# Expert rows turned by transposing DMA transfers into a ring of four-tile buffers, in place of TensorE turns and VectorE casts

## The chip, the cores and the metric

One core of one Trainium2 chip runs the whole kernel. The metric is the device time of one execution in microseconds. The kernel before takes 602.44 us (median of 3 runs, 602.22 to 602.79).

## The reference

The input `x` has 4 sequences of 512 tokens with 256 numbers each, 2048 tokens in all. Cut to what matters:

```
xn  = layernorm(x)
s   = recurrent_attention_and_mlp(xn)          # gated linear attention, then a gated MLP
logits = xn @ router_w.T + expert_bias         # 16 experts
top_w, top_idx = top_k(softmax(logits), 4)     # 4 experts per token, weights scaled to sum 1
for each of its 4 experts e:                   # I = 224 hidden numbers
    out_e = (silu(xn @ gate[e]) * (xn @ up[e])) @ down[e]
y   = sum over the 4 experts of top_w[e] * out_e
out = x + s * silu(y)
```

## The kernel before

**Stages.** Up to about 85 us the kernel normalizes the tokens, splits them into two fp16 halves (a high part and the low rest), turns them and projects them. Up to about 360 us it runs attention, MLP and routing; SyncE loads the experts' gate and up weights on the way. From about 363 to 573 us it runs the experts, which is the loop that this change is about. Then two accumulators in DRAM are read back, combined and written out.

**Rows in DRAM.** `rows_scratch` (`rows_dram`, L82) is a table in DRAM with one row for each pair of token and expert, sorted by expert and padded to 80 tiles of 128 rows. Padding rows are zero. A row holds 256 fp32 words that are really 512 fp16 numbers (256 high parts, then 256 low parts), then a scale, the token's number and 16 expert weights: `ROW = D + 2 + E` = 274 words (L61). ScalarE's queue zeroes the table with 16 transfers in the projection stage (`zero`, L604 to L607). GpSimd fills it with 64 indirect DMAs (`scatter`, L518) while attention runs, from the SBUF tensor `rows` (L199).

**The expert loop.** 80 tiles run in 5 groups of `UN` = 16. For tile u:

- SyncE loads its 128 rows, 137 KB, into slot u of `X` (`load_rows`, L438). Group 0 is loaded ahead of the loop. Later rows wait on the semaphore `y_slots`, which GpSimd raises each time it starts to send out a tile (L452).
- TensorE turns the rows with four matmuls against an fp16 identity into a PSUM bank (`transpose_rows`, L1214), two tiles ahead. VectorE casts that bank to fp16 in `xT`, a buffer of two tiles (`rows_out`, L1014).
- TensorE multiplies by the expert's gate and up weights, six matmuls of 448 columns (`gate_up`, L1304).
- ScalarE applies silu (`tile_silu`, L739) and VectorE multiplies (`hidden`, L1105), both with the scale out of `X`. TensorE turns the result (`transpose_hidden`, L1312), ScalarE copies it to SBUF (`tile_rest`, L746), TensorE multiplies by the down weights (`down`, L1319), and ScalarE scales by the expert's weight out of `X` into `y`, a ring of 16 tiles (`tile_out`, L753).
- GpSimd adds the tile to an accumulator in DRAM with one indirect DMA of 128 rows of 1 KB (`add_out`, L549). There are two accumulators, `y_scratch0` and `y_scratch1`, for even and odd tiles. A tile waits until the last DMA into its own accumulator has landed:

```
wait(pool, y_out[u % 2], g * (16 * UN // 2) + 16 * (u // 2))
```

**Order.** Each engine has its own instruction stream, written out by hand. In the loop TensorE issues, for each u: turn of the rows of tile u+2, gate/up of u+1, turn of the hidden values of u, down of u-1 (`tiles`, L1326). ScalarE issues silu of u+1, the copy of u, the output of u-1 (L762). VectorE issues the cast of u+2 and the multiply of u+1 (L1111). Ahead of the loop the first two tiles' rows are turned within the last MLP product (L1223). SyncE's queue then holds, in order: the 16 row loads of group 0, the down weights in two parts (L434), the residual input, and the row loads of the loop.

Of the kernel before, what the change touches and what calls it, by code (L numbers as in the profile page):

```python
# [39 lines left out]
def build_block(nc, x, Wq, Wk, Wkg1, Wkg2, bkg2, Wv, Wg, bg, Wo, ln1_w, ln2_w, W1, W3, W2,  # L40
# [20 lines left out]
    ROW = D + 2 + E  # L61
# [24 lines left out]
    with ExitStack() as ctx:  # L86
# [57 lines left out]
        zrow_f = sb("zrow", [P, 2 * P + 32], F32, att)  # L144
# [21 lines left out]
        def rsb(name, shape=(P, NT, E), dt=F32):  # L166
# [54 lines left out]

        X = sb("X", [P, UN, ROW], F32)
        X16 = X[:, :, :].bitcast(F16)
        sb("fill2", [P, KC * T + KC * D - UN * ROW], F32)

        xT = sb("xT", [P, 2, 2, KC, P], F16)
# [26 lines left out]
            row_dve row_rstd an2_ready tpn_ready an2hi_ready an2lo_ready gu_ready sg_ready hf_ready w2_ready xc_ready y_zero ew_ready ewh_ready wd_in xt_ready xe_ready eg_ready sl_ready  # L253
# [3 lines left out]
        x_in = [sem(f"row_in{i}") for i in range(UN)]  # L257
# [108 lines left out]
        def _(sp):  # L366
# [71 lines left out]
            def load_rows(g, u):  # L438
                sp.dma_start(X[:, u, :], rows_dram[bass.ds((g * UN + u) * P, P), :]).then_inc(x_in[u], 16)
# [3 lines left out]
            for u in range(UN):  # L443
                load_rows(0, u)
# [13 lines left out]
            for c in range(PIECES):  # L458
                for i, dst in enumerate((ysum, ysum2)):
                    sp.dma_start(dst[c].rearrange("p (t d) -> p t d", t=TPP),  # L460
                                 y_dram[i].rearrange("(t p) d -> p t d", p=P)[:, c * TPP:(c + 1) * TPP, :])\
                        .then_inc(x_in[c], 16)
# [8 lines left out]
        def _(pool):  # L471
# [4 lines left out]
                           channel_multiplier=1).then_inc(s["zero_row"], 1)  # L476
            step(nc.gpsimd.iota(rows[:, :, TOKEN_C:TOKEN_C + 1].bitcast(U32), pattern=[[P, NT], [0, 1]], base=0,
# [71 lines left out]
            def add_out(g, u):  # L549
# [4 lines left out]
                    y_dram[u % 2], bass.IndirectOffsetOnAxis(ap=X[:, u, TOKEN_C:TOKEN_C + 1].bitcast(U32), axis=0),  # L554
# [15 lines left out]
        def _(act):  # L570
# [168 lines left out]
            def tile_silu(g, u):  # L739
                t = g * UN  # L740
                act.wait_ge(s["eg_ready"], t + (u + 3))
                act.wait_ge(s["hm_ready"], t + (u + 1))
                nc.scalar.activation(sl[:, u % 2, :], M[u % 2][:, 0:I], ACT.Silu, scale=X[:, u, SCALE_C:SCALE_C + 1])\  # L743
                    .then_inc(s["sl_ready"], 1)
# [8 lines left out]
            def tile_out(g, u):  # L753
# [5 lines left out]
                nc.scalar.activation(y[:, u, :], sum_ps[:, u % 2, 0:D], ACT.Copy, scale=X[:, u, bass.ds(e + WEIGHT_C, 1)])\  # L759
# [28 lines left out]
        def _(dve):  # L788
# [169 lines left out]
            step(nc.vector.tensor_tensor(rows[:, :, WEIGHT_C:ROW], wgt[:, :, :], un(sm[:, :]), ALU.mult))  # L958
# [52 lines left out]

# [362 lines left out]
```

## Time and profile before

| | |
|---|---|
| median of 3 runs | 602.44 us |
| the profiled execution | 603.41 us |
| its span, first to last instruction | 601.7 us |
| TensorE busy over the span | 460.3 us, 77% |
| VectorE busy | 380.9 us, 63% |
| ScalarE busy | 203.2 us, 34% |
| GpSimd busy | 308.2 us, 51% |
| DMA bytes | 90.42 MB, mean 150 GB/s |

The profile is one execution. A busy share is an average over stages that have different limits, so the stage that is changed has to be read by itself. The chain of waits follows back, from the last instruction, what released each step. A DMA issued by GpSimd shows twice: as 1.55 us of GpSimd's time, in which its descriptors are made, and as a landing, counted from the start of the issue. For the DMA queues, q0 is GpSimd's, q1 is SyncE's and q10 is ScalarE's; their share is the time that packets took, as a share of the 16 DMA engines together, so packets of two queues that overlap on one engine count twice.

### The profile page before, as it was taken

The page shows a single profiled execution, that of the slowest core. Times are in us where ns is not written, and L with a number is a line of the kernel's source. Part 1 is how long each engine was busy: PE and PEld are TensorE (multiplying, and loading weights), DVE is VectorE, ACT ScalarE, POOL GpSimd, SP SyncE. Part 2 cuts the span into 40 slices and gives each one's busy share as a digit, 9 for nine tenths or more (in the row PEclk, how much of TensorE's full clock was granted, in tenths as well). Part 3 has the DMA queues.
Part 4 walks back from the last instruction along what each step waited for, and adds up shares of the span by engine and source line. Part 5 has one row for each costly group of instructions (what it writes and reads, how often), then busy time and mean ns, then how long its engine had stood idle before and what let it go on. Part 6 is the DMA issues. An engine that isn't in the chain of part 4 may idle for free.

```text
span 601.7 us, 9618 instructions
## 1 busy us (share of the span) xinstructions
PE 460.3 (77%) x2362; PEld 275.4 (46%) x2363; DVE 380.9 (63%) x620; ACT 203.2 (34%) x435; POOL 308.2 (51%) x250
## 2 busy tenths in 40 slices
PE   0159961666666979989989998999999999999400
PEld 0124430222232446536636465776767767677200
DVE  5981339999988998998385554444444444444155
ACT  0325541012012313311354433544545445444221
POOL 3591002355766846857670002666666656665625
PEclk9988995866677999989999999999999999999855
DMA  8308993336664524523397945676667657764484
GB/s 273 85 20 265 294 333 115 103 90 190 234 211 127 177 87 128 157 95 101 100 371 240 257 91 152 109 113 108 114 103 111 112 101 109 109 96 50 56 273 150
DMA packets 78616, 90.42 MB, mean 150 GB/s; under 512 B 7704, under 2 KB 66808, under 8 KB 78584
## 3 DMA queue, kind: packets, MB, share of 16 engines
q1 hardware_dynamic: 47584, 54.82, 31.5%
q0 software_dynamic: 14592, 19.47, 19.9%
q10 hardware_dynamic: 16408, 15.73, 8.6%
q8 instruction: 16, 0.26, 0.2%
q14 instruction: 16, 0.13, 0.1%
HBM read 50.66 MB, written 39.34 MB: 150 GB/s over the span
## 4 chain that ended last, share of the span: by engine, by line
PE 48%; DVE 28%; DMA 8%; issue 8%; ACT 3%; POOL 2%; SPq 1%; ACTq 1%; POOLq 0%; DVEq 0%
PE mm_ps L313 28%; PE sum_ps L313 11%; DVE st L898 6%; DVE kv L887 4%; DMA vrep<-v_scratch 3%; PE turn_ps L1218 3%; PE mm_ps L1316 3%; DVE rows L852 2%; DMA y_scratch<-y,X 2%; DMA wa_raw<-in_L_attn_Wg_dram 2%; DVE ghead L1055 1%; DVE w_gu L1125 1%; PE sum_ps L1210 1%; POOL qs L531 1%; DVE h_mlp L1026 1%
## 5 line engine op out<-in xcount | busy, mean ns | idle before, releaser
L553 POOL DMA_INDIRECT y_scratch<-y,X x80 | 124.4, 1555 | 130.4 <-ACT y L759 79.1
L531 POOL TENSOR_TENSOR qs<-st,q_sb 128x1024 f32<-128x1024 f32 x32 | 75.5, 2362 | 110.7 <-DVE st L898 57.0
L1210 PE MATMUL sum_ps<-qs,sumk 128*128 128x512 f32 x128 | 80.4, 763 | 34.6 <-POOL qs L531 34.6
L313 PE MATMUL mm_ps<-w_gu,xT 128*128 x480 | 103.9, 353 | 1.8 <-DVEq L1103 1.5
L1108 DVE SCALAR_TENSOR_TENSOR h<-mm_ps,X,sl 128x224 f32<-128x224 f32 x80 | 36.0, 450 | 77.6 <-ACT sl L743 77.6
L313 PE MATMUL sum_ps<-wd,hT 112*128 x320 | 82.3, 380 | 0.0
L898 DVE TENSOR_TENSOR_SCAN st<-sum_ps,kv 128x512 f32<-128x512 f32 x64 | 75.4, 1209 | 0.8
L1018 DVE CAST xT<-turn_ps 128x512 f16<-128x512 f32 x80 | 55.2, 691 | 31.0 <-PE turn_ps L1218 31.0
L520 POOL DMA_INDIRECT rows_scratch<-rows,slot_u x64 | 65.1, 1017 | 16.1 <-issue 15.3
L313 PE MATMUL mm_ps<-an2T,w 128*128 128x512 f16 x264 | 62.5, 391 | 7.8 <-DVE h_mlp L1026 7.0
L1210 PEld LDWEIGHTS sum_ps<-qs,sumk 128*128 128x128 f32 x128 | 27.6, 232 | 74.2 <-POOL qs L531 50.4
L743 ACT ACTIVATE sl<-mm_ps,X 128x224 f32<-128x224 f32 x80 | 35.8, 448 | 66.9 <-PE mm_ps L313 66.9
L313 PEld LDWEIGHTS mm_ps<-w_gu,xT 128*128 128x128 f16 x480 | 43.7, 98 | 32.0 <-issue 2.7
L313 PEld LDWEIGHTS sum_ps<-wd,hT 112*128 112x128 f32 x320 | 54.3, 190 | 4.6 <-issue 0.2
L759 ACT ACTIVATE y<-sum_ps,X 128x256 f32<-128x256 f32 x80 | 38.0, 474 | 44.8 <-PE sum_ps L313 43.6
L313 PE MATMUL mm_ps<-w,h_mlp 128*128 128x256 f32 x192 | 47.6, 393 | 1.0 <-DVE h_mlp L1026 1.0
L313 PEld LDWEIGHTS mm_ps<-an2T,w 128*128 128x128 f16 x264 | 26.3, 101 | 44.2 <-issue 9.5
L313 PE MATMUL mm_ps<-anT,w_a 128*128 (+1 forms) x168 | 41.7, 398 | 0.9 <-ACT anT L611 0.9
L313 PEld LDWEIGHTS mm_ps<-w,h_mlp 128*128 128x128 f32 x192 | 34.0, 189 | 13.7 <-issue 9.2
L887 DVE TENSOR_TENSOR kv<-vrep,mm_ps 128x1024 f32<-128x1024 f32 x32 | 38.8, 1211 | 1.6 <-DMA vrep<-v_scratch 1.0
L1218 PE MATMUL turn_ps<-ident,X 128*128 128x128 f16 x320 | 30.9, 219 | 2.5 <-issue 2.3
L1218 PEld LDWEIGHTS turn_ps<-ident,X 128*128 128x128 f16 x320 | 24.2, 97 | 15.1 <-issue 4.5
(170 smaller groups left out, 520.8 us busy)
## 6 DMA issues: line engine op xcount, KB each, us to landing
vrep<-v_scratch SPq DMA_DIRECT2D x64, 256.0 KB
rows_scratch<-zrow ACTq DMA_DIRECT2D x16, 685.0 KB, 6.8
X<-rows_scratch SPq DMA_DIRECT2D x80, 137.0 KB, 2.6
w_gu<-y_scratch SPq DMA_DIRECT2D x16, 256.0 KB, 6.1
y_scratch<-zrow ACTq DMA_DIRECT2D x6, 640.0 KB, 6.8
w_gu<-in_L_ffn_gate_proj_dram SPq DMA_DIRECT2D x16, 224.0 KB, 6.3
w_gu<-in_L_ffn_up_proj_dram SPq DMA_DIRECT2D x16, 224.0 KB, 6.6
wd<-in_L_ffn_down_proj_dram SPq DMA_DIRECT2D x1, 3136.0 KB, 17.4
```

Of the source, the lines that this page charges most:

```text
L313: last = nc.tensor.matmul(out_ap, lhsT, rhs, start=(n == 0), stop=(n == len(pairs) - 1))
L520: nc.gpsimd.indirect_dma_start(rows_dram, bass.IndirectOffsetOnAxis(ap=slot_u[:, j, t:t + 1], axis=0), rows[:, t, :], None).then_inc(s["sc ...
L531: nc.gpsimd.tensor_tensor(qs[:, u % 2, :, :], st[:, u % 2, :, :], pair_bc(q_sb[:, TOK(a)]), ALU.mult).then_inc(s["qs_ready"], 1)
L553: nc.gpsimd.indirect_dma_start(y_dram[u % 2], bass.IndirectOffsetOnAxis(ap=X[:, u, TOKEN_C:TOKEN_C + 1].bitcast(U32), axis=0), y[:, u, :], ...
L743: nc.scalar.activation(sl[:, u % 2, :], M[u % 2][:, 0:I], ACT.Silu, scale=X[:, u, SCALE_C:SCALE_C + 1])\
L759: nc.scalar.activation(y[:, u, :], sum_ps[:, u % 2, 0:D], ACT.Copy, scale=X[:, u, bass.ds(e + WEIGHT_C, 1)])\
L887: nc.vector.tensor_tensor(kv[:, r, :, :], vrep[:, r, :, :], pair_bc(K_BANK), ALU.mult).then_inc(s["kv_ready"], 1)
L898: nc.vector.tensor_tensor_scan(st[:, r, j, :], A_BANK, kv[:, r, j, :], 0.0, ALU.mult, ALU.add).then_inc(s["st_ready"], 1)
L1018: nc.vector.tensor_copy(xT[:, u % 2, :, :, :].rearrange("p a c n -> p (a c n)"), PS[u % 2]).then_inc(s["xe_ready"], 1)
L1108: nc.vector.scalar_tensor_tensor(out=h[:, u % 2, :], in0=M[u % 2][:, I:2 * I], scalar=X[:, u, SCALE_C:SCALE_C + 1], in1=sl[:, u % 2, :], o ...
L1210: last = nc.tensor.matmul(O0, sumk[:, off:off + P], qs[:, u % 2, j, :], start=(dd == 0), stop=(dd == DH - 1))
L1218: last = nc.tensor.matmul(PS[u % 2][:, n * P:(n + 1) * P], X16[:, u, n * P:(n + 1) * P], ident16[:, :], start=True, stop=True)
```

## The change

- The rows grow from 274 to 288 words (`ROW = D + 32`); the 14 new words are zeroed by one more GpSimd memset at the start, and the 16 zeroing transfers write 720 KB each, not 685.
- SyncE no longer loads `X`. For every four tiles it issues one transposing DMA (`load_turned`) that reads 512 rows by 512 fp16 numbers from DRAM and writes them turned into one of 4 slots of the ring `xT` (each slot [128, 4, 512] fp16), and one plain DMA (`load_meta`) that brings the 18 words of scale, token and weights of 512 rows, 72 bytes each, into `meta`.
- In the loop the turned load waits until the gate/up products of the four tiles that held the slot are done (`eg_ready`); the load of `meta` waits on `y_slots`.
- TensorE's four turning matmuls and VectorE's cast per tile are gone, with the two tiles turned ahead of the loop. `gate_up` waits for the turned load every fourth tile, `tile_silu` for `meta`.
- The final sums wait on semaphores of their own.

```diff
-    ROW = D + 2 + E
+    META = 2 + E
+    ROW = D + 32
...
-        X = sb("X", [P, UN, ROW], F32)
-        X16 = X[:, :, :].bitcast(F16)
-        sb("fill2", [P, KC * T + KC * D - UN * ROW], F32)
-
-        xT = sb("xT", [P, 2, 2, KC, P], F16)
+        SUB = 4
+        RING = UN // SUB
+        xT = sb("xT", [P, RING, 2 * KC, SUB * P], F16)
+        meta = sb("meta", [P, UN, META], F32)
...
-            def load_rows(g, u):
-                sp.dma_start(X[:, u, :], rows_dram[bass.ds((g * UN + u) * P, P), :]).then_inc(x_in[u], 16)
+            row_halves = rows_dram.bitcast(F16)
+
+            def load_turned(g, r):
+                sp.dma_start_transpose(xT[:, r, :, :], row_halves[bass.ds((g * UN + r * SUB) * P, SUB * P), 0:2 * D])\
+                    .then_inc(xt_in[r], 16)
+
+            def load_meta(g, r):
+                sp.dma_start(meta[:, r * SUB:(r + 1) * SUB, :],
+                             rows_dram[bass.ds((g * UN + r * SUB) * P, SUB * P), D:D + META].rearrange("(t p) c -> p t c", p=P))\
+                    .then_inc(meta_in[r], 16)
...
-            for u in range(UN):
-                load_rows(0, u)
+            for r in range(RING):
+                load_turned(0, r)
+                load_meta(0, r)
             load_down(0, E - 2)
...
             with sp.Fori(1, GROUPS) as g:
-                for u in range(UN):
-                    sp.wait_ge(s["y_slots"], g * UN + (u + 3))
-                    load_rows(g, u)
+                for r in range(RING):
+                    sp.wait_ge(s["eg_ready"], (g - 1) * UN + (r * SUB + SUB + 2))
+                    load_turned(g, r)
+                    sp.wait_ge(s["y_slots"], g * UN + (r * SUB + SUB + 2))
+                    load_meta(g, r)
...
+            step(nc.gpsimd.memset(rows[:, :, D + META:ROW], 0.0))
...
             def tile_silu(g, u):
                 t = g * UN
+                if u % SUB == 0:
+                    act.wait_ge(meta_in[u // SUB], 16 * (g + 1))
...
-            def rows_out(g, u):
-
-                dve.wait_ge(s["xt_ready"], g * UN + (u + 1))
-                wait(dve, s["eg_ready"], g * UN + (u + 1) if not (isinstance(g, int) and g == 0 and u < 2) else 0)
-                nc.vector.tensor_copy(xT[:, u % 2, :, :, :].rearrange("p a c n -> p (a c n)"), PS[u % 2]).then_inc(s["xe_ready"], 1)
...
-            def transpose_rows(g, u):
-                pe.wait_ge(x_in[u], 16 * (g + 1))
-                pe.wait_ge(s["xe_ready"], g * UN + (u + 1))
-                for n in range(2 * KC):
-                    last = nc.tensor.matmul(PS[u % 2][:, n * P:(n + 1) * P], X16[:, u, n * P:(n + 1) * P], ident16[:, :],
-                                            start=True, stop=True)
-                last.then_inc(s["xt_ready"], 1)
...
             def gate_up(g, u, e):
                 pe.wait_ge(s["ew_ready"], e + 1)
-                pe.wait_ge(s["xe_ready"], g * UN + (u + 3))
+                if u % SUB == 0:
+                    pe.wait_ge(xt_in[u // SUB], 16 * (g + 1))
                 pe.wait_ge(s["hm_ready"], g * UN + (u + 1))
                 triple(pe, M[u % 2][:, 0:2 * I],
-                       [(xT[:, u % 2, hl, kc, :], w_gu[:, bass.ds(e, 1), wl, kc, :].rearrange("p a n -> p (a n)"))
+                       [(xT[:, u // SUB, hl * KC + kc, u % SUB * P:(u % SUB + 1) * P], w_gu[:, bass.ds(e, 1), wl, kc, :].rearrange("p a n -> p (a n)"))
```

The readers of scale, token and weights (`tile_silu`, `tile_out`, `hidden`, `add_out`) take them from `meta` in place of `X`, and the calls of `rows_out` and `transpose_rows` are taken out.

## Rows read from the trace of the kernel before

**Rows 1.** Windows: length, busy time (instructions) of PE, PEld, DVE, ACT, POOL; PEclk, DMA share, GB/s.

```profile
370.00:556.00 186.00, 183.98 (x1196) 129.58 (x1194) 85.42 (x150) 89.60 (x225) 115.11 (x74) 1.00 0.65 101
```

**Rows 2.** Instruction groups, 370 to 556 us: busy us, mean ns, idle before, releasers.

```profile
L553 POOL DMA_INDIRECT y_scratch<-y,X x74 | 115.1, 1556 | 125.1 <-ACT y L759 77.3 <-DMA y_scratch<-y,X 33.0 <-issue 14.8
...
L1018 DVE CAST xT<-turn_ps 128x512 f16<-128x512 f32 x75 | 51.9, 692 | 30.2 <-PE turn_ps L1218 30.2
...
L1218 PE MATMUL turn_ps<-ident,X 128*128 128x128 f16 x296 | 28.7, 219 | 1.7 <-issue 1.6
```

**Rows 3.** Chain of waits within the loop: start us, us, what.

```profile
374.53 0.22 PE turn_ps L1218 x4
...
376.97 0.23 PE turn_ps L1218 x4
```

**Rows 4.** Chain of waits across the first group boundary.

```profile
404.08 1.14 PE mm_ps L313 x6
...
407.31 1.31 PE mm_ps L313 x6
```

**Rows 5.** Timeline of POOL, the sends of finished tiles: start, duration, idle before.

```profile
371.13 1.62 POOL L553 DMA_INDIRECT y_scratch<-y,X  x1 [55.68 <-ACT y L759]
...
407.81 1.55 POOL L553 DMA_INDIRECT y_scratch<-y,X  x1 [0.35 <-issue]
411.61 1.55 POOL L553 DMA_INDIRECT y_scratch<-y,X  x1 [2.24 <-DMA y_scratch<-y,X]
...
437.15 1.57 POOL L553 DMA_INDIRECT y_scratch<-y,X  x1 [2.40 <-issue]
...
466.23 1.55 POOL L553 DMA_INDIRECT y_scratch<-y,X  x1 [1.12 <-DMA y_scratch<-y,X]
...
546.79 1.55 POOL L553 DMA_INDIRECT y_scratch<-y,X  x1 [0.30 <-issue]
...
551.35 1.55 POOL L553 DMA_INDIRECT y_scratch<-y,X  x1 [0.31 <-issue]
554.10 1.55 POOL L553 DMA_INDIRECT y_scratch<-y,X  x1 [1.19 <-DMA y_scratch<-y,X]
557.89 1.55 POOL L553 DMA_INDIRECT y_scratch<-y,X  x1 [2.24 <-DMA y_scratch<-y,X]
...
568.71 1.55 POOL L553 DMA_INDIRECT y_scratch<-y,X  x1 [0.32 <-issue]
```

**Rows 6.** DMA queues, 370 to 550 us: packets, MB, share; issues: KB, us to landing.

```profile
q0 software_dynamic: 10213, 9.31, 46.8%
q1 hardware_dynamic: 9256, 9.02, 18.5%
...
y_scratch<-y,X POOLq DMA_INDIRECT x72, 3.9
```

**Rows 7.** DMA totals, 328 to 334 us, when only row loads run.

```profile
DMA packets 1507, 1.47 MB, mean 246 GB/s; under 512 B 163, under 2 KB 1507, under 8 KB 1507
```

**Rows 8.** DMA totals, 299 to 322 us, when expert weights are loaded.

```profile
DMA packets 8215, 8.34 MB, mean 363 GB/s; under 512 B 669, under 2 KB 7766, under 8 KB 8214
```

**Rows 9.** DMA queue q10, 5.5 to 9 us, tiny transfers of constants.

```profile
q10 hardware_dynamic: 569, 0.02, 10.1%
```

**Rows 10.** Timeline ahead of the loop, and SyncE's row loads in it.

```profile
327.23 7.46 SPq L439 DMA_DIRECT2D X<-rows_scratch  x16
...
334.73 13.82 SPq L435 DMA_DIRECT2D wd<-in_L_ffn_down_proj_dram  x2
...
349.61 12.00 PE L313 MATMUL mm_ps<-w,h_mlp 128*128 128x256 f32 x48 [0.96 <-DVE h_mlp L1026]
...
375.48 158.07 SPq L439 DMA_DIRECT2D X<-rows_scratch  x64
```

**Rows 11.** The page's DMA issues: count, KB each, us to landing.

```profile
wd<-in_L_ffn_down_proj_dram SPq DMA_DIRECT2D x1, 3136.0 KB, 17.4
```

**Rows 12.** Chain of waits in the projection stage.

```profile
82.65 3.72 ACTq L606
```

More of the change, by code:

```diff
@@ L142, in build_block @@
         qs = sb("qs", [P, 2, 2, L], F32, att)
[L144 removed]
+        zrow_f = sb("zrow", [P, ROW], F32, att)
         zrow = zrow_f[:, 0:ROW]
@@ L256, in build_block @@
         y_out = [s["y_out0"], s["y_out1"]]
-        x_in = [sem(f"row_in{i}") for i in range(UN)]
+        xt_in = [sem(f"xt_in{i}") for i in range(RING)]
+        meta_in = [sem(f"meta_in{i}") for i in range(RING)]
+        sum_in = [sem(f"sum_in{i}") for i in range(NT // 2)]
         raw_in = [sem(f"raw_in{i}") for i in range(E // 2)]
@@ L553, in add_out @@
                 nc.gpsimd.indirect_dma_start(
-                    y_dram[u % 2], bass.IndirectOffsetOnAxis(ap=X[:, u, TOKEN_C:TOKEN_C + 1].bitcast(U32), axis=0),
+                    y_dram[u % 2], bass.IndirectOffsetOnAxis(ap=meta[:, u, 1:2].bitcast(U32), axis=0),
                     y[:, u, :], None, compute_op=ALU.add).then_inc(y_out[u % 2], 16)
@@ L758, in tile_out @@
                 act.sem_inc(s["act_turn3"], 1)
-                nc.scalar.activation(y[:, u, :], sum_ps[:, u % 2, 0:D], ACT.Copy, scale=X[:, u, bass.ds(e + WEIGHT_C, 1)])\
+                nc.scalar.activation(y[:, u, :], sum_ps[:, u % 2, 0:D], ACT.Copy, scale=meta[:, u, bass.ds(e + 2, 1)])\
                     .then_inc(s["ye_ready"], 1)
@@ L957, in _ @@
             step(nc.vector.reciprocal(sm[:, :], sm[:, :]))
-            step(nc.vector.tensor_tensor(rows[:, :, WEIGHT_C:ROW], wgt[:, :, :], un(sm[:, :]), ALU.mult))
+            step(nc.vector.tensor_tensor(rows[:, :, WEIGHT_C:WEIGHT_C + E], wgt[:, :, :], un(sm[:, :]), ALU.mult))
             dve.wait_ge(s["cum_ready"], 1)
@@ L1107, in hidden @@
                 dve.wait_ge(s["ht_ready"], g * UN + (u + 1))
-                nc.vector.scalar_tensor_tensor(out=h[:, u % 2, :], in0=M[u % 2][:, I:2 * I], scalar=X[:, u, SCALE_C:SCALE_C + 1],
+                nc.vector.scalar_tensor_tensor(out=h[:, u % 2, :], in0=M[u % 2][:, I:2 * I], scalar=meta[:, u, 0:1],
                                                in1=sl[:, u % 2, :], op0=ALU.mult, op1=ALU.mult).then_inc(s["hm_ready"], 1)
@@ L1112, in tiles @@
                 for u in range(UN):
-                    if not (last and u >= UN - 2):
-                        rows_out(g + (u + 2) // UN, (u + 2) % UN)
                     if not (last and u == UN - 1):
@@ L1329, in tiles @@
                         e_next = expert(pe, g * UN + u + 1)
-                    if not (last and u >= UN - 2):
-                        transpose_rows(g + (u + 2) // UN, (u + 2) % UN)
                     if not (last and u == UN - 1):
```

16 lines of the change are left out of this document (5 added, 11 removed).

## The prediction

> **What bounds the kernel now.** The page's whole-span shares mix stages, so I read the expert loop by itself. The windows show TensorE busy 183.98 of 186 us at a granted clock of 1.00 [rows 1]; the reader sees an engine with no gap to give. The chain of waits confirms it: inside the loop it is TensorE after TensorE, from one turn of rows to the next 2.44 us apart, of which the turn is 0.22 us [rows 3]. At a group boundary two gate/up products stand 3.23 us apart [rows 4], 0.8 more, and the next one is late by some 0.2 as well: about 1.0 us per group, or 0.06 per tile.
>
> The third view is GpSimd's timeline, and it changes the picture. 79 intervals lie between its first send at 371.13 and its last at 568.71, 197.6 us or 2.50 per tile [rows 5], which is TensorE's pace (2.44 + 0.06). But GpSimd does not idle behind TensorE with much to spare. Of its idle time 77.3 us end with ScalarE's tile, and 33.0 with the landing of an earlier send, 14.8 with an issue of its own [rows 2]. Where it is late, tile follows tile as fast as its own chain allows: 437.15 to 466.23 is 12 tiles in 29.08 us, 2.42 per tile [rows 5]. That chain is: send, land 3.9 us after the send began [rows 6], wake and start again, with one send in flight per accumulator, so two tiles per turn. The kernel has two limits that differ by 1 to 3%, and the change takes work from one of them only.
>
> **The change, part by part.**
>
> *TensorE and VectorE.* Removed from each tile: 4 turning matmuls, 0.22 us on the chain [rows 3]. The LDWEIGHTS of the turns run beside matmuls, so nothing more goes with them. TensorE's pace becomes 2.44 - 0.22 + 0.06 = 2.28 per tile. VectorE's cast of 692 ns per tile [rows 2] goes too; VectorE is busy 85 of 186 us [rows 1] and nobody waits for it longer after, so 0. If TensorE alone set the end, this would be worth 79 x 0.22 = 17.4 us.
>
> *The sends without any row load beside them.* The row loads' issues end at 375.48 + 158.07 = 533.6 us [rows 10]. After that, sends into one accumulator follow at 546.79 and 551.35, 4.56 us for two tiles [rows 5]. So the chain alone can do 9.1 us per four tiles, 2.28 per tile, about TensorE's new pace. With a row load per tile beside it, it did 4 x 2.42 = 9.7. The present loads therefore cost the chain 0.6 us per four tiles.
>
> *Late sends.* Five times a send starts 3.2 to 4.2 us after the one before; the first is 407.81 to 411.61, the last 554.10 to 557.89 [rows 5], and the last has no row load beside it. Of each some 1 us is not made good by shorter intervals that follow. I keep 5 us over the loop, 0.06 per tile. Today part of this hides in the slack behind TensorE; once the chain is the limit, nothing hides it.
>
> *The turned load.* The trace has no transposing transfer. It moves 512 KB per four tiles. At the rate of the row loads by themselves, 246 GB/s [rows 7], that is 2.1 us of all 16 DMA engines; at the rate of the weight loads, 363 GB/s [rows 8], 1.4 us. From the other side, the slowest packets in the loop are the accumulating ones: 46.8% of 16 engines over 180 us for 10213 packets, 132 ns each [rows 6]. If the transfer reads pieces of 256 bytes, 2048 of them, at that price it would take 2048 x 132 / 16 = 16.9 us. I take 2.1, the nearest kind (same table, same queue). The row loads that go take 18.5% of 2880 us for 9256 packets, 58 ns each [rows 6], 2.0 us per four tiles. So in engine time the exchange is even. What differs is the lump: 128 KB at a time is now spread over the tiles, and 512 KB will come at once. A send has 8 packets per engine. Beside a row load, at most 8 row packets of 58 ns stand between them, 0.46 us. Beside the lump, whatever share of 2.1 us falls between them does, and the lump is longer than the gap between two sends' data, so it meets a send of each accumulator. I take half of it, 1.1 us per four tiles, and keep 0 (it fits in between) and 2.1 (all of it stands ahead of a send) as ends.
>
> The Trainium skill, "DMA: Bandwidth & Descriptors", section "Latency and other measured facts", gives a DMA transpose 261 GB/s where the middle dimension is not contiguous, for a constraint that pieces are joined to at least 4 KB. By that figure the transfer takes an estimated 2.0 us, which would leave the sum as it is. Joined pieces would also make the coarse end more likely. No run here shows it so far.
>
> *The load of meta.* 512 pieces of 72 bytes per four tiles. Lower price: the tiny packets of constants, 10.1% of 16 x 3.5 us for 569, 10 ns each [rows 9], 0.3 us of 16 engines. Upper: like a row packet, 58 ns, 1.8 us. I take 0.3, the nearer size, of which 0.1 falls on a send.
>
> *Waits and queues.* SyncE issues 40 DMAs in place of 80. Row loads took 7.46 / 16 = 0.47 us each to issue [rows 10]. A transposing one may take more; the slowest issue on the critical chain is 3.72 us [rows 12]. Even then two issues per four tiles take 4.2 of 9 us and SyncE keeps up. The turned load is released 12 tiles before its use. Behind it stands the wait of `meta` for GpSimd's send of the sixth tile from the slot's start, which leaves 11 tiles; both fit while GpSimd is less than some 9 tiles behind TensorE. Beyond that TensorE waits, and later at 13 tiles for room in `y`; this costs nothing, since GpSimd then sets the end. Ahead of the loop, four turned loads at 3.72 and four of `meta` at 0.47 take 16.8 us, and the down weights go out at 344 in place of 334.73, landing 17.4 later [rows 10, 11] at 361.5. They are wanted one gate/up product after the MLP's last product, which ends at 361.6 [rows 10]. Cover: about 1 us at the upper bound, 10 at the lower; each microsecond beyond it would cost one.
>
> *Ends of the stage.* The two tiles turned ahead of the loop sat in a gap of 0.96 us in which TensorE waited for VectorE anyway [rows 10]: 0. In the first two tiles of the loop the turns and their waits go: -0.6. The table's rows are 5% longer; the last zeroing transfer holds ScalarE for 3.72 us on the chain [rows 12], and the last four transfers with 35 KB more each, at the rates of [rows 7, 8], add 0.4 to 0.6; I take 0.4. GpSimd's new memset at the start is a fraction of a microsecond and ends before the weights land: 0.
>
> *Sum.* The loop goes by GpSimd's chain: (9.1 + 1.1 + 0.1) / 4 + 0.06 = 2.64 per tile, against 2.28 for TensorE. 79 x 2.64 = 208.6, against 197.6: +11.0. With -0.6 and +0.4: +10.8 on the profiled execution of 603.41 us (span 601.7, 1.7 around it). That execution is 1.0 above the median of 602.44; against the median the forecast is 613 us.
>
> **The rivals.**
>
> *A. The lump slips between the sends (faster).* If packets of the two queues alternate finely, or the lump is served mostly while sends prepare their descriptors, the chain runs at 9.1 to 9.5 per four tiles: 2.34 to 2.44 with the late sends, 185 to 193 us, a gain of 5 to 13. I name 593. For it: the DMA engines are busy only 0.65 of the time [rows 1], and row loads are no longer released by the very event that starts a send. Against it: any lump longer than a gap must meet a send.
>
> *B. An even exchange (no change).* The new loads cost the chain what the old ones did, and the late sends stay partly hidden: 2.50 per tile, 602. For it: equal engine time.
>
> *C. Transposing is slow (much slower).* One mechanism: the transfer's own time. It decides from the point where four sends (142 packets each x 132 ns / 16 = 1.17 us, 4.7 in all [rows 6]), the lump and `meta` exceed the chain's 10.3 us, that is from 5.3 us per lump. At twice my price (4.2 us), half on the sends, it is (9.1 + 2.1 + 0.1) / 4 + 0.06 = 2.89, or +31; at the upper bound (4.7 + 16.9 + 0.3) / 4 = 5.5 per tile, +235 and 838 us. I name 650. The Trainium skill, "VectorE: DVE Perf Modes", section "The three transpose paths", gives 1309 ns for a 128 x 128 block by DMA. Sixteen blocks to a transfer, one after another, would be an estimated 20.9 us, and would make this rival the outcome.
>
> *D. GpSimd's chain is not a limit of its own (faster).* If its sends would follow TensorE to 2.28 per tile: 79 x 2.28 = 180.1, -17.5, 585. Against it: 2.42 where it is behind, and the last 9 intervals, 546.79 to 568.71, with no row load beside them, still averaged 2.44 [rows 5].
>
> **How the numbers follow.** Forecast 0.37 (its own range 605 to 630), A 0.33, B 0.12, C 0.13, D 0.05. A measurement of this kernel tells a change from none at about 0.2%, 1.2 us. Faster: A, D and a third of B, 0.42. Within: 0.07. Slower: the forecast, C and a little of B, 0.51. The range is 590 to 640: it takes in most of A, all of B and the forecast and the mild end of C.
>
> **What would show it.** TensorE's busy share in the loop falls below 0.95, and the end of the loop is reached by sends that trail the last down product by several tiles. The sends' median landing rises from 3.9 to above 4.2 us, in bursts once per four tiles; a median at 3.8 would be A. The turned load's packets and share over the loop give its engine time: 4 x 2.1 us of 16 engines per group if I priced it right, 17 if C. TensorE waiting for a DMA into `xT` means C. Sends that follow at 2.3 with TensorE still full means D. What would make the prediction wrong is how the DMA engines deal out two queues when one of them transposes, which nothing in this trace shows.

## The result and the profile after

The changed kernel takes 607.16 us (median of 6 runs, 606.04 to 610.15) against 602.33 for the kernel before (6 runs, 601.01 to 603.59): ratio 1.009, 95% interval 1.0063 to 1.0118, slower by 0.9%. Forecast were 613 us and slower: the direction came true, the forecast loss of 10.6 us was more than twice the measured 4.8. The profiled execution takes 607.11 us, its span is 605.3; before they were 603.41 and 601.7.

The windows of the changed kernel's loop (length, then busy time and instructions of PE, PEld, DVE, ACT, POOL, then PEclk, DMA share, GB/s), which answer to [rows 1]:

```profile
370.00:550.00 180.00, 174.67 (x923) 116.32 (x922) 34.73 (x77) 91.85 (x231) 107.31 (x69) 0.99 0.68 100
```

VectorE fell from 85.42 of 186 us to 34.73 of 180. TensorE is still shown 0.97 busy, but with less work in it, and what that means is seen in its chain. The chain of waits inside the loop, start and duration, answers to [rows 3]:

```profile
428.66 1.14 PE mm_ps L317 x6
429.80 0.22 PE mm_ps L1309 x2
430.01 0.87 PE sum_ps L317 x4
430.88 1.14 PE mm_ps L317 x6
...
439.88 1.11 issue
441.00 1.31 PE mm_ps L317 x6
```

From one gate/up product to the next it is 2.22 us, where it was 2.44: the turn and its 0.22 us are gone. The last two lines are a group boundary. The timeline of GpSimd's sends, which answers to [rows 5], shows who sets the end instead (start, duration, idle before; the first, a stretch, the 66th and the last):

```profile
371.11 1.62 POOL L569 DMA_INDIRECT y_scratch<-y,meta  x1 [55.71 <-ACT y L777]
...
421.61 1.55 POOL L569 DMA_INDIRECT y_scratch<-y,meta  x1 [2.89 <-DMA y_scratch<-y,meta]
423.47 1.55 POOL L569 DMA_INDIRECT y_scratch<-y,meta  x1 [0.30 <-issue]
426.07 1.55 POOL L569 DMA_INDIRECT y_scratch<-y,meta  x1 [1.05 <-ACT y L777]
428.08 1.55 POOL L569 DMA_INDIRECT y_scratch<-y,meta  x1 [0.46 <-issue]
433.00 1.55 POOL L569 DMA_INDIRECT y_scratch<-y,meta  x1 [3.37 <-DMA y_scratch<-y,meta]
434.86 1.55 POOL L569 DMA_INDIRECT y_scratch<-y,meta  x1 [0.31 <-issue]
...
541.29 1.55 POOL L569 DMA_INDIRECT y_scratch<-y,meta  x1 [1.18 <-ACT y L777]
...
572.57 1.55 POOL L569 DMA_INDIRECT y_scratch<-y,meta  x1 [0.75 <-issue]
```

The 79 intervals take 201.46 us against 197.58, which is 3.9 us, where the profiled execution changed by 3.7. The first send stands where it stood (371.11, 371.13), and from the last send to the end of the span it is 32.7 us, before 33.0. The reader should look at the intervals one by one: short, short, short, long. Seventeen of the first 65 are longer than 3.1 us, most of them exactly four tiles after the one before, and between tile 65 and the end there is none. SyncE's timeline has the same rhythm: one turned load per four tiles, the last at 531.18.

```profile
426.14 1.97 SPq L445 DMA_TRANSPOSE xT<-rows_scratch  x1
436.99 0.38 SPq L449 DMA_DIRECT2D meta<-rows_scratch  x1
437.59 1.84 SPq L445 DMA_TRANSPOSE xT<-rows_scratch  x1
...
531.18 1.83 SPq L445 DMA_TRANSPOSE xT<-rows_scratch  x1
```

The issues at 426.14 and 437.59 come 0.07 and 0.05 us after the sends at 426.07 and 437.54, and this is no chance. Of the 16 turned loads in the loop, 14 are issued within 0.4 us after the start of a send. SyncE's queue stands at the wait of `meta` for `y_slots`, which GpSimd raises as it starts a send; the next turned load, whose own wait has long been over, follows behind `meta`. The send just before such a turned load lands after 4.8 to 6.6 us, against about 3.4 at the quiet end.

Some of GpSimd's lines name ScalarE's `y` as releaser. A releaser is the last event of several that the profile sees, and here it is not the one that held the send: by tile 21 (426.07) the tile was ready 7.8 us before its send, by tile 65 18 us. Only the landing of the send before it in its accumulator is left.

The last down product ends at 552.2, 20 us ahead of the last send. At the end of the loop TensorE has finished, and the chain of waits is sends alone (DMA, then wake and issue, 4.5 us for two tiles):

```profile
559.30 3.41 DMA y_scratch<-y,meta
562.72 0.89 issue
563.72 0.11 issue
563.83 3.41 DMA y_scratch<-y,meta
```

The DMA queues of the loop (packets, MB, share of 16 engines; then issues, KB and us to landing) answer to [rows 6]:

```profile
q0 software_dynamic: 9808, 8.93, 39.8%
q1 hardware_dynamic: 41733, 8.98, 28.3%
...
y_scratch<-y,meta POOLq DMA_INDIRECT x69, 3.8
meta<-rows_scratch SPq DMA_DIRECT2D x16, 36.0 KB, 2.7
xT<-rows_scratch SPq DMA_TRANSPOSE x16, 5.1
```

SyncE's queue moves the same bytes in 4.5 times as many packets, and their time rose from 18.5% of 180 us to 28.3%. The sends' median landing did not rise (3.8, before 3.9). Their tail did: of the sends from 425 to 436 us the slowest landed after 6.2.

Two things in these shares need care. A share is the sum of the times of the packets, and packets of one queue overlap too, so it can pass 100% and is not the time in which an engine was occupied. And a packet's whole time is booked where the packet starts. What is called packet time below is this sum, divided by 16 engines.

### The profile page after: what moved, and what is told of

Read it like the earlier page. It is cut to its first block, busy times and chain, and to the rows that moved or that the text cites. A ratio compares the mean times of both kernels' runs of the same rounds, so it can differ in the third digit from the quotient of the medians.

```text
span 605.3 us, 8591 instructions
## 1 busy us (share of the span) xinstructions
PE 447.5 (74%) x2042; PEld 258.5 (43%) x2043; DVE 325.8 (54%) x540; ACT 203.0 (34%) x435; POOL 308.8 (51%) x251
## 3 DMA queue, kind: packets, MB, share of 16 engines
HBM read 40.18 MB, written 40.37 MB: 133 GB/s over the span
## 4 chain that ended last, share of the span: by engine, by line
PE 34%; DVE 29%; DMA 17%; issue 11%; POOL 3%; ACT 3%; ACTq 1%; SPq 1%; POOLq 0%; DVEq 0%
PE mm_ps L317 22%; DMA y_scratch<-y,meta 13%; PE sum_ps L317 7%; DVE st L916 6%; DVE kv L905 3%; DMA vrep<-v_scratch 2%; DVE rows L870 2%; PE sum_ps L1215 2%; PE mm_ps L1309 2%; POOL qs L547 2%; DVE w_gu L1130 1%; DVE ghead L1065 1%; DMA w_gu<-y_scratch 1%; DVE h_mlp L1036 1%; DVE xn L864 1%
## 5 line engine op out<-in xcount | busy, mean ns | idle before, releaser
L569 POOL DMA_INDIRECT y_scratch<-y,meta x80 | 124.4, 1555 | 134.3 <-ACT y L777 72.3
L1115 DVE SCALAR_TENSOR_TENSOR h<-mm_ps,meta,sl 128x224 f32<-128x224 f32 x80 | 36.1, 451 | 151.5 <-ACT sl L761 151.5
L1215 PE MATMUL sum_ps<-qs,sumk 128*128 128x512 f32 x128 | 82.1, 777 | 32.8 <-POOL qs L547 32.8
L317 PEld LDWEIGHTS mm_ps<-w_gu,xT 128*128 128x128 f16 x480 | 46.7, 98 | 50.1 <-issue 11.7
L1215 PEld LDWEIGHTS sum_ps<-qs,sumk 128*128 128x128 f32 x128 | 28.1, 236 | 73.6 <-POOL qs L547 49.0
L761 ACT ACTIVATE sl<-mm_ps,meta 128x224 f32<-128x224 f32 x80 | 35.8, 447 | 55.9 <-PE mm_ps L317 50.5
L777 ACT ACTIVATE y<-sum_ps,meta 128x256 f32<-128x256 f32 x80 | 37.9, 474 | 45.2 <-PE sum_ps L317 40.4
L1309 PE MATMUL mm_ps<-ident,h 128*112 128x128 f32 x160 | 30.9, 275 | 1.1 <-DVE h L1115 1.1
L768 ACT ACTIVATE hT<-mm_ps 112x256 f32<-112x256 f32 x80 | 30.1, 376 | 0.0
L740 ACT ACTIVATE oT<-sum_ps 128x512 f32<-128x512 f32 x8 | 4.8, 598 | 75.3 <-PE sum_ps L1215 75.3
```

The costliest lines, as they stand in the source:

```text
L317: last = nc.tensor.matmul(out_ap, lhsT, rhs, start=(n == 0), stop=(n == len(pairs) - 1))
L569: nc.gpsimd.indirect_dma_start(y_dram[u % 2], bass.IndirectOffsetOnAxis(ap=meta[:, u, 1:2].bitcast(U32), axis=0), y[:, u, :], None, comput ...
L768: nc.scalar.activation(hT[:, u % 2, :, :], M[2 + u % 2][0:HK, 0:IC * P].rearrange("p (i n) -> p i n", i=IC), ACT.Copy).then_inc(s["he_read ...
L1115: nc.vector.scalar_tensor_tensor(out=h[:, u % 2, :], in0=M[u % 2][:, I:2 * I], scalar=meta[:, u, 0:1], in1=sl[:, u % 2, :], op0=ALU.mult, ...
L1215: last = nc.tensor.matmul(O0, sumk[:, off:off + P], qs[:, u % 2, j, :], start=(dd == 0), stop=(dd == DH - 1))
L1309: last = nc.tensor.transpose(M[2 + u % 2][0:HK, i * P:(i + 1) * P], h[:, u % 2, i * HK:(i + 1) * HK], ident[:, :])
```

## The experiments

Each ran against the kernel before on the same chip; the ratio is to that, and the median of the kernel before lay between 601.9 and 603.5 us from one set of runs to the next, so medians of different sets compare to about 1 us. e1 to e4 leave work out or spoil values and do not compute the result; the others do. The per-tile columns are read off GpSimd's timeline of each profile: the first 65 intervals between sends, beside which rows are loaded, and the last 14, beside which none are. One profile is one execution: that of e9 is the longest of its 11 (603.6 us), those of e2, e4, e5 and e7 the shortest of their 6, 4, 10 and 4.

| | median us | ratio (95%) | first send | last send | per tile, 65 | per tile, 14 |
|---|---|---|---|---|---|---|
| before | 602.33 | 1 | 371.13 | 568.71 | 2.50 | 2.50 |
| changed | 607.16 | 1.009 (1.006 to 1.012) | 371.11 | 572.57 | 2.62 | 2.23 |
| e1 no turned loads | 589.0 | 0.978 (0.976 to 0.980) | 372.83 | 555.45 | 2.33 | 2.23 |
| e2 tiny meta | 604.8 | 1.005 (1.003 to 1.007) | 371.02 | 569.15 | 2.57 | 2.23 |
| e3 plain lump | 601.5 | 1.000 (0.998 to 1.002) | 370.84 | 566.97 | 2.54 | 2.23 |
| e4 before, no turns | 594.9 | 0.989 (0.987 to 0.991) | 372.51 | 559.36 | 2.39 | 2.24 |
| e5 SUB = 2 | 602.1 | 0.998 (0.996 to 1.000) | 370.16 | 563.57 | 2.49 | 2.25 |
| e6 SUB = 1 | 606.5 | 1.007 (1.004 to 1.010) | 385.57 | 571.22 | 2.36 | 2.29 |
| e7 three accumulators | 594.4 | 0.987 (0.983 to 0.991) | 372.10 | 552.62 | 2.31 | 2.17 |
| e8 before, three accumulators | 608.3 | 1.009 (1.006 to 1.013) | 371.59 | 567.10 | 2.49 | 2.41 |
| e9 SUB = 1, down first | 599.8 | 0.995 (0.993 to 0.997) | 381.60 | 568.69 | 2.39 | 2.27 |
| e10 SUB = 2, down first | 598.4 | 0.992 (0.989 to 0.994) | 371.68 | 564.45 | 2.48 | 2.25 |
| e11 SUB = 1, three accumulators | 603.0 | 1.001 (0.999 to 1.002) | 380.65 | 561.30 | 2.31 | 2.20 |
| e12 SUB = 1, down split | 597.1 | 0.990 (0.986 to 0.993) | 371.92 | 563.22 | 2.45 | 2.29 |

**e1: the changed kernel without the turned loads of groups 1 to 4.**

```diff
-                    sp.wait_ge(s["eg_ready"], (g - 1) * UN + (r * SUB + SUB + 2))
-                    load_turned(g, r)
...
-                    pe.wait_ge(xt_in[u // SUB], 16 * (g + 1))
+                    pe.wait_ge(xt_in[u // SUB], 16)
```

> Leaves out the turned loads of groups 1 to 4 (16 transfers); the tiles of those groups use the ring as group 0 left it, so their values are not the reference's. All else is as in the changed kernel, the loads of meta too. Theory (the sends' chain is the limit, and a turned load in flight delays it): the chain falls from 2.55 to 2.24-2.32 us per tile, the long interval once per four tiles goes, 584 to 590 us. Rival (TensorE or a wait on the ring is the limit): TensorE's pace stays and the time stays within 3 us of 607.

Measured 589.0 us. The sends go at 2.33 per tile where turned loads would be beside them, and only 3 of the 79 intervals are longer than 3.1 us. Its first, 66th and last send:

```profile
372.83 1.62 POOL L567 DMA_INDIRECT y_scratch<-y,meta  x1 [55.69 <-ACT y L775]
...
524.20 1.55 POOL L567 DMA_INDIRECT y_scratch<-y,meta  x1 [1.64 <-DMA y_scratch<-y,meta]
...
555.45 1.55 POOL L567 DMA_INDIRECT y_scratch<-y,meta  x1 [0.91 <-issue]
```

The rival, a limit in TensorE or in the ring, is out. Two facts fall off: a turned load costs the chain at least 4 x (2.62 - 2.33) = 1.16 us, and 18 us of the changed kernel's time hang on 16 transfers. At least, since in e1 TensorE is close again: it makes a tile per 2.25 us, and the sends trail their tiles by only 1 to 3 us up to tile 65. Against the quiet end of the changed kernel, less `meta`, it would be 4 x (2.62 - 2.23 - 0.05) = 1.36 us.

**e2: the loads of meta brought down to one partition.**

```diff
-                    load_meta(g, r)
+                    sp.dma_start(meta[0:1, r * SUB:(r + 1) * SUB, :],
+                                 rows_dram[r * SUB * P:(r + 1) * SUB * P, D:D + META].rearrange("(t p) c -> p t c", p=P)[0:1])\
+                        .then_inc(meta_in[r], 16)
```

> The loads of meta in groups 1 to 4 bring one partition instead of 128 (4 pieces in place of 512, and those of group 0), so the outputs of those groups are scaled and placed by group 0's numbers; the turned loads stay, issued at the same point. Theory (the turned load is what delays the sends): 604 to 607 us, the long interval per four tiles stays. Rival (512 pieces of 72 bytes are the cost): 590 to 598.

Measured 604.8 us, as the theory had it: 512 small pieces per four tiles cost the chain 4 x 0.05 = 0.2 us, or less, as the profile of e2 is its shortest. The long intervals stay (15 of them). SyncE's queue from 371 to 541 us, first e2's line, with almost nothing but turned loads in it:

```profile
q1 hardware_dynamic: 33408, 8.40, 25.2%
```

and then e1's, with only the loads of meta:

```profile
q1 hardware_dynamic: 8554, 0.68, 4.0%
```

These price both transfers: 25.2% of 170 us over 16 turned loads is 2.7 us of packet time each, and 4.0% is 0.43 us for a load of meta. The 2.7 hold rare packets that took over 0.5 us each (42 of the 32768 in e2); the median packet of 256 bytes took 18 ns, which gives 2.3 us.

**e3: the same lump, not turned.**

```diff
-                sp.dma_start_transpose(xT[:, r, :, :], row_halves[bass.ds((g * UN + r * SUB) * P, SUB * P), 0:2 * D])\
+                sp.dma_start(xT[:, r, :, :], row_halves[bass.ds((g * UN + r * SUB) * P, SUB * P), 0:2 * D]
+                             .rearrange("(t p) c -> p t c", p=P))\
```

> Every turned load is a plain DMA of the same 512 KB into the same slot, in 512 pieces of 1 KB; the rows aren't turned, so the values are not the reference's. Theory A (the lump costs, whatever its form): within 2 us of 607, with the same long interval. Theory B (the turning costs: 2048 pieces per transfer and the way they are written): a plain lump costs the sends about what the single row loads did or less, 592 to 600 us.

Measured 601.5 us, between the two expectations, just outside B's 600. The long intervals, A's sign, stay: 17 of the first 65, but shorter, and the loads are issued as close behind a send as before. So the lump alone makes them and the turning lengthens them. The queue's line over the same window:

```profile
q1 hardware_dynamic: 16896, 8.98, 20.5%
```

Less 6.8 us for meta, that is 28.1 us of 170, 1.75 us of packet time per plain lump against 2.7 per turned one. So turning costs 5.7 us of the kernel's time (607.2 to 601.5), and the rest of the loss is in the lump and in `meta`.

**e4: the kernel before, with the turns and casts taken out and nothing put in.**

```diff
-                pe.wait_ge(s["xe_ready"], g * UN + (u + 3))
+                pe.wait_ge(x_in[u], 16 * (g + 1))
...
-                       [(xT[:, u % 2, hl, kc, :], w_gu[:, bass.ds(e, 1), wl, kc, :].rearrange("p a n -> p (a n)"))
+                       [(X16[:, u, (hl * KC + kc) * P:(hl * KC + kc + 1) * P], w_gu[:, bass.ds(e, 1), wl, kc, :].rearrange("p a n -> p (a n)"))
...
-                    if not (last and u >= UN - 2):
-                        transpose_rows(g + (u + 2) // UN, (u + 2) % UN)
...
-                    if not (last and u >= UN - 2):
-                        rows_out(g + (u + 2) // UN, (u + 2) % UN)
```

> The kernel before with TensorE's turns and VectorE's casts left out and nothing in their place: gate/up reads the rows as loaded, so the values are not the reference's. The plain load of 137 KB per tile stays. Theory (two limits close together): 79 x (2.50 - 2.42 to 2.48) = 2 to 6 us faster than before, 596 to 600, not 17. Rival (TensorE alone was the limit): 79 x 0.22 = 17 us faster, 585.

Measured 594.9 us: the whole removal, alone, is worth 7 us and not 17. The first, 66th and last send:

```profile
372.51 1.62 POOL L553 DMA_INDIRECT y_scratch<-y,X  x1 [55.65 <-ACT y L759]
...
528.01 1.55 POOL L553 DMA_INDIRECT y_scratch<-y,X  x1 [1.08 <-ACT y L759]
...
559.36 1.55 POOL L553 DMA_INDIRECT y_scratch<-y,X  x1 [0.88 <-issue]
```

It lands 1 us beyond the theory's 2 to 6, in part because the last 14 sends have no load beside them and run at 2.24, not 2.42. TensorE makes a tile per 2.25 us here, the sends take 2.39, and the 66th send trails its tile by 7.3 us: the sends set the end. In the kernel before the 66th trails by 1.3, and 43 of the 80 start within 1.2 us of their tile: there TensorE sets the pace. With e3 and e2 the change now splits into steps, each measured: removal -7; then lumping four tiles and loading meta apart +6.6 (594.9 to 601.5), of which meta some 2.4 by e2; then turning +5.7. The sum is +5.3, against +4.8 measured directly; the steps are differences of neighbouring medians, so this agreement tests only the drift of the kernel before (601.9 there, 602.3 here).

**e5 and e6: smaller lumps.**

```diff
-        SUB = 4
+        SUB = 2        # e6: SUB = 1, and sum_in = meta_in with its waits raised by 16 * GROUPS
```

> The changed kernel with SUB = 2: a turned load of 256 KB per two tiles. Theory (a send waits for the whole lump that meets it; the bytes are the same): each delay halves, and a smaller lump fits better into the gaps between sends; the chain's 2.62 per tile beside loads falls to 2.50-2.58, 601 to 605 us. Rival (the number of transposing transfers costs, by start-up or issue): 608 to 615.

> The changed kernel with SUB = 1: a turned load of 128 KB and a meta load per tile, with the final sums' semaphores shared with meta's. Theory (lump size sets the delay): 2.42-2.52 per tile, 597 to 604 us. Rival (cost per transfer): 610 to 625, slower than SUB = 2.

SUB = 2 came out as the theory had it, 602.1 us. SUB = 1 missed both of its ranges: 606.5. Its loop is the fastest of the three (2.36 per tile), but its first send comes at 385.57. SyncE's timeline has the reason, 16 turned loads at 1.2 us of issue each (one took 1.6) with their loads of meta, ahead of the down weights (e6):

```profile
329.37 1.31 SPq L445 DMA_TRANSPOSE xT<-rows_scratch  x1
330.74 0.57 SPq L449 DMA_DIRECT2D meta<-rows_scratch  x1
...
357.76 1.19 SPq L445 DMA_TRANSPOSE xT<-rows_scratch  x1
359.00 0.58 SPq L449 DMA_DIRECT2D meta<-rows_scratch  x1
359.62 7.40 SPq L439 DMA_DIRECT2D wd<-in_L_ffn_down_proj_dram  x2
```

Thus the rival "a cost per transfer" holds as well, in another place than thought: in SyncE's queue ahead of the loop.

**e7 and e8: three accumulators.** Added to the changed kernel (e7) and to the kernel before (e8):

```diff
+        ACC = [u % 3 for u in range(15)] + [1]
...
-                wait(pool, y_out[u % 2], g * (16 * UN // 2) + 16 * (u // 2))
+                wait(pool, y_out[ACC[u]], g * (16 * ACC.count(ACC[u])) + 16 * ACC[:u].count(ACC[u]))
...
-                nc.vector.tensor_tensor(ysum[c], ysum[c], ysum2[c], ALU.add).then_inc(s["ysum_ready"], 1)
+                nc.vector.tensor_tensor(ysum[c], ysum[c], ysum2[c], ALU.add).then_inc(s["ysum_part"], 1)
+                dve.wait_ge(s["ysum_part"], c + 1)
+                nc.vector.tensor_tensor(ysum[c], ysum[c], ysum3[c], ALU.add).then_inc(s["ysum_ready"], 1)
```

The cut leaves out that the third accumulator is zeroed and read back too, and that the waits of ScalarE and of the loads of meta on `y_slots` are raised by two tiles.

> The changed kernel with three accumulators in DRAM for the tiles' sums in place of two, so that a send waits for the third last to land; the final stage reads three and adds twice. Theory (two sends in flight were the limit): the loop runs at TensorE's 2.28 per tile, -20 us, and the final stage adds 5 to 7: 590 to 594 us, faster than both kernels. Rival (the DMA engines or GpSimd's issue are the limit, not the number of sends in flight): the loop stays at 2.5 and the time is 608 to 614.

> The kernel before with three accumulators. Theory (TensorE holds it at 2.44 plus group ends, the sends barely behind): the loop gains 2 to 5 us at its end, the final stage loses 5 to 7: 603 to 607 us. Rival (the sends were its real limit): 595 or less.

e7 takes 594.4 us. It leaves nothing out, and is faster than both kernels. The loop runs close to TensorE's pace; 64 of the 80 sends start within 1.2 us of their tile:

```profile
372.10 1.62 POOL L571 DMA_INDIRECT y_scratch<-y,meta  x1 [55.88 <-ACT y L782]
...
552.62 1.55 POOL L571 DMA_INDIRECT y_scratch<-y,meta  x1 [1.15 <-DMA y_scratch<-y,meta]
```

180.5 us for 79 intervals, 2.285 per tile; the tiles themselves come out of ScalarE 2.255 us apart. The prediction put TensorE's own pace at 2.28. From the last send to the end it is 38.6 us, 5.9 more than in the changed kernel, as priced. e8 takes 608.3, 1 us beyond its range: the kernel before gains 1.6 us at its last send and pays 5.9 at its end. So the third accumulator is worth 13 us where TensorE has been relieved and is a loss where it has not. That is the clearest sign that both limits stood side by side, and it rules out the rival that the DMA engines or GpSimd's issue were the limit.

**e9 to e12: small lumps with a start in time.** e9 and e10 issue the first part of the down weights ahead of the turned loads; e11 is e9 with three accumulators; e12 puts both parts ahead of the second half of them:

```diff
+            load_down(0, E - 2)
+            for r in range(RING // 2):
+                load_turned(0, r)
+                load_meta(0, r)
+            sp.wait_ge(s["gu_ready"], 2 * NF * B)
+            load_down(E - 2, E)
+            for r in range(RING // 2, RING):
+                load_turned(0, r)
+                load_meta(0, r)
```

> SUB = 1 as in e6, with the first part of the down weights issued ahead of the 16 turned loads of group 0 in SyncE's queue. In e6 the loop ran at 2.35 us per tile but its first send came at 385.6 us instead of 371.1, and the down weights were issued at 359.6. Theory (that wait alone made e6 slow, and small lumps delay the sends least): first send back at 371 to 373, loop 2.33-2.40, 590 to 595 us, faster than before and than SUB = 4. Rival (e6's pace was so low only because the loop started late with tiles piled up ahead, or turned loads of later tiles come late): 600 to 607.

> SUB = 2 as in e5, with the down weights first. There the down weights were issued at 342.4 and came in time, so the order should be worth nothing: 600 to 603 us. If it gains more than 3 us, e5's start was late too.

> e9 with the three accumulators of e7. Theory (TensorE's 2.28 per tile is then the only limit of the loop): 1 to 5 us off the loop against e9, 5.8 more at the end as in e7: 592 to 598 us, no faster than e9. Rival (sends are still delayed in e9 by more than that): below e9 by over 3 us.

> SUB = 1 with both parts of the down weights ahead of the second half of group 0's turned loads. In e9 only the first part was moved: the second stood behind all 16 turned loads, went out at 369.2 and TensorE waited 8.5 us for it; the loop itself ran at 2.37 us per tile. Theory (start-up alone hides the gain of small lumps): first send at 371 to 373, 2.35-2.42 per tile, 590 to 595 us. Rival (the late start is what let e6 and e9 run at 2.36; started in time, the sends go at SUB = 4's 2.55 or SUB = 2's 2.44): 598 to 606.

e9 missed (599.8): I had moved only the first of two parts. TensorE's timeline in e9 shows it waiting for the other, which stood behind all 16 turned loads:

```profile
374.32 2.42 PE L317 MATMUL mm_ps<-w_gu,xT 128*128 x6 [8.54 <-DMA wd<-in_L_ffn_down_proj_dram]
```

e11 has the same late start (380.65) and ends at 603.0; its number was missed by 5 us. In the profiles its loop is 6.4 us shorter than e9's (180.7 against 187.1), its first send 1.0 earlier and its end 5.5 longer (38.7 against 33.2), so its span is 1.9 shorter. Its median, though, is 3.1 above e9's. The profile of e9 is its longest, 3.8 above its median, so what the third accumulator is worth at SUB = 1 can't be read from this pair, and e9's 2.39 per tile may be above its usual pace. e12 starts in time and takes 597.1 us, 2 us beyond its range: its 65 intervals average 2.45, and one of them, the second send's, is 6.2 us long, where the residual input's 2 MB load was on the queues; without that one they average 2.39. So the theory's start and pace nearly came true, and its time lies between the two ranges, 1 us short of the rival's. Part of e6's 2.36 may be owed to its late start. Against the changed kernel it is 10 us faster, by lump size and order of issue alone.

e10 was expected at 600 to 603 and took 598.4. The profiles of e5 and e10 are alike (spans 596.7 and 596.8, last sends 563.57 and 564.45), but ten runs of e5 spread from 598.4 to 605.2 and six of e10 from 596.1 to 598.8. The profiled execution of e5, 598.4, is the lowest of its ten. The expectation of e10 said that a gain of over 3 us would mean a late start in e5; the medians differ by 3.7, and e5's first send, at 370.16, was not late, so that sign failed. What spreads e5's runs is open.

## Why the prediction was right

**What bounds the kernel: right.** Two limits within a few per cent. e4 shows it from one side (7 us for work that is 17 us long on TensorE), e7 and e8 from the other. One reading on the way was off: the 77.3 us of GpSimd's idle time that end with ScalarE's tile [rows 2] hold the 55.68 before the first send [rows 5]. Within the loop it is 22, less than the 33.0 that end with a landing.

**TensorE and VectorE: right.** 2.28 per tile forecast, 2.255 measured in e7. That VectorE's 52 us of casts are worth nothing by themselves was argued, and no run takes them out alone; the gain of the removal is no larger than the turns account for.

**The turned load: right in its cost on the sends, low in its own time, and the half was luck.** Forecast 2.1 us of engine time, half of it on the chain, 1.1 per four tiles. Measured 2.7 of packet time (e2) and 1.16 to 1.36 on the chain (e1). The 58 ns per row packet became 25.2% x 16 x 170 us / 33408 = 20.5 ns per packet, and there are four per row. The upper bound of 16.9 us, and rival C with it, was far off. By the Trainium skill ("DMA: Bandwidth & Descriptors", "Latency and other measured facts") the transfer would take an estimated 2.0 us; the trace has 2.7 of packet time, and 2.6 us from the first packet to the end of the last in the median of the 16. The 1309 ns per block of the Trainium skill ("VectorE: DVE Perf Modes", "The three transpose paths"), taken one after another, does not describe these transfers.

How the lump delays a send is seen beside the send of 468.85 and the turned load issued 0.07 us after it. The first two lines are their issues. The stretches of the queues that follow are 471 to 472.4 (q1 alone) and 472.7 to 474.2 us:

```profile
468.85 1.55 POOL L569 DMA_INDIRECT y_scratch<-y,meta  x1 [1.05 <-ACT y L777]
468.92 2.31 SPq L445 DMA_TRANSPOSE xT<-rows_scratch  x1
...
q1 hardware_dynamic: 1446, 0.37, 123.5%
...
q0 software_dynamic: 252, 0.23, 100.9%
q1 hardware_dynamic: 38, 0.00, 2.6%
```

At the quiet end of the loop a send's data starts 2.1 us after its issue and is through at 3.3. The turned load's packets run from 1.3 us after its issue to 3.9, the medians of the 16. Issued together, the lump is already under way when the send's data is due at 471.0. The send does not share the engines with it but comes behind it: its data starts some 3.5 to 5.0 us after the issue (3.7 in the median) instead of 2.1. The plain lump of e3 is through earlier, and there the data starts some 3.0 us after the issue. So about 1.5 of the lump's 2.6 us stand ahead of the send. The prediction chose its half between two ends without a reason; that it came out rests on the moment of issue, which it had not looked at. Its argument for A, that row loads are no longer released by the event that starts a send, was wrong: `meta`'s wait ties them to it. No run moves the turned load to another moment between two sends, so what that would gain is not known.

The longest interval in the loop is an exception to this picture. It follows the turned load issued at 426.14; the lines are of the stretches 428.8 to 429 (q1), 429 to 430.2 (q1), 430.2 to 431.1 and 431.1 to 432.4 us:

```profile
q1 hardware_dynamic: 65, 0.02, 484.4%
...
q1 hardware_dynamic: 38, 0.01, 12.5%
...
q1 hardware_dynamic: 945, 0.24, 118.7%
q0 software_dynamic: 16, 0.02, 11.2%
...
q0 software_dynamic: 268, 0.25, 120.8%
q1 hardware_dynamic: 32, 0.00, 2.6%
```

From 429 to 430.2 us almost no packet starts and 8 GB/s move. The engines are not simply idle, though: among the 65 packets of the first line are 19 that took about 1.4 us each in place of 18 ns, and they are open all that time. Then the second half of the lump passes, and only then the send. Among the packets of the other 15 turned loads are at most 10 that took so long at a time, and why they come was not found out.

**Meta: right in kind.** 0.3 us of engine time and 0.1 on a send forecast; 0.43 of packet time and some 0.2 measured.

**The sum: 6 us too high, by one step.** The forecast let the loaded pace of 2.64 run over all 79 intervals, 208.6 us. The trace has 65 intervals at 2.62 (170.2 us; at 2.64, 171.6) and 14 at 2.23 (31.3; at 2.64, 37.0). The last 14 tiles have no load beside them in either kernel: the rows of the last group are fetched early. I had used exactly that stretch of the kernel before to read the unloaded pace and then did not give the changed kernel its unloaded end. This is 5.7 of the 7.1 us between forecast and measured loop. That the loaded pace itself came out (2.64, measured 2.62) is in part errors that cancel. From what was measured, the quiet chain (8.9 us per four tiles), the turned load (1.4) and `meta` (0.2) add up to 10.5 us, or 2.62 per tile, without the term of 0.06 for late sends; the forecast had 9.1, 1.1 and 0.1, and the term made good what they lacked.

**The ends of the stage.** -0.6 and +0.4 us were forecast. The first send moved by -0.02 us and the stretch behind the last by -0.3; no run separates the two terms.

**Late sends: wrong as a term.** I counted five intervals above 3.1 us. The timeline of before has ten, from 3.2 to 4.2, and they do not add to the chain as a term of their own: without a turned load (e1) three are left, and in the unloaded end of the changed kernel none. Two of before's ten lie in its own unloaded end, which stays unexplained. The unloaded pair of sends takes 4.47 us, not 4.56.

**Queues: right.** A turned load of 512 KB takes SyncE 1.8 to 3.1 us to issue, below the bound of 3.72. The down weights went out at 338.6 and came in time. With 16 transfers of 128 KB in their place they went out at 359.6 and did not (e6), which is the cost past the cover that the prediction named. Late in the loop ScalarE waits three times, 5.4 us in all, for `meta`, whose load waits for a send; TensorE's tiles come 2.31 us apart instead of the 2.25 of e1, e4 and e7, which these waits nearly account for. As forecast, this costs nothing, as the sends set the end.

**The rivals.** A asked that the sends ignore the lump; e1 would have been level with the changed kernel. B's time (602) was as near as the forecast: the measured 607.2 is 5 us from the one and 6 from the other. Its ground, an even exchange, was wrong: the exchange cost 12 us and the removal gave 7. D is out by e4.

**The signs it named.** Two came true: the sends trail the last down product by 20 us, and TensorE never waits for a DMA into `xT`. Two did not. TensorE's busy share in the loop is 0.97, not below 0.95, and the sends' median landing is 3.8, not above 4.2. By the prediction's own words a median at 3.8 would be rival A, which is out. A median can't show what happens to one send in four; the bursts of 4.8 to 6.6 us do.

**How sure it was.** Slower had 0.51, faster 0.42, and the range of 590 to 640 took in both. The account of what bounds the kernel and what the lump does to it holds up; the direction was little more than an even bet, and rested on the half that was luck.

## What to carry to other kernels

Before work is taken off the busiest engine, read the next limit from a stretch in which the busiest engine is not the one waited for; its pace there is the most that the change can reach. If only a part of the loop is loaded, price the two parts apart. A serial chain of small DMAs (one in flight per destination) is sensitive to the longest transfer that it can meet, so the size of a background load counts beside its bytes (e5, e12). Look also at what releases it: here 14 of 16 lumps were issued within 0.4 us behind a send. When a limit has been removed from one side, lift the other in the same step: here more accumulators were a loss before the change and made it a gain after it.

## What the runs showed of the hardware

- A DMA transpose of 512 KB of fp16 (512 x 512) from DRAM takes 2.7 us of packet time on 16 DMA engines beside other traffic (e2), where a plain load of the same bytes takes 1.75 (e3). It is recorded as 2048 packets of 256 bytes, 18 ns each in the median. Landing is 5.1 us after issue in the loop, plain 3.9.
- Its issue holds SyncE for 1.8 to 3.1 us at 512 KB, and mostly for 1.2 us at 256 KB and at 128 KB alike (e5, e6); a plain issue takes 0.3 to 0.6 as a rule. Behind the down weights or the residual input in the queue one such issue took 9.7 us (e6) and 9.0 (e9).
- Beside a turned or a plain lump of 512 KB issued with it, an accumulating indirect DMA of 128 KB moved its data behind the lump: from some 3.7 us (turned) or 3.0 us (plain, e3) after its issue, against 2.1 alone.
- The page counts 40.18 MB read from HBM for the changed kernel and 50.66 for e3, which differs only in that its loads are plain. The difference of 10.48 MB is the 20 turned loads of 512 KB in full, and e1, with 16 of them left out, shows 40.18 too: this count leaves the reads of transposing transfers out.
